# Three transposes taken from TensorE to DMAs on SyncE's queue, weight slabs spread evenly, masks issued earlier, in a fused transformer layer

## The edit

"tr" for tiles 8 to 31, "tro" and "tr3" leave TensorE, the stream and VectorE's copies; SP issues a transposing DMA for each, of 128x1024 bf16 (256 KB) directly into the transposed tile. x1 and its statistics ("ln2x", "ln2t") come in two successive batches. The first Q and KV loads of the attention are issued ahead of the projections of group 2. Masks are put on VectorE's program in the batch whose scores they belong to, after "norm", where they came in the batch behind, ahead of "norm". The rates of the slabs change; six "gamma" fewer are in the first program.

```diff
-SLABS = (0.25, 0.75, 0.6, 0.6, 0.6)
+SLABS = (0.25, 0.4, 0.4, 0.5, 0.65)
     def tr(t):
-        qjob("tr", t)
+        if t < 8:
+            qjob("tr", t)
+        else:
+            qs.append(("trd", t))
...
+    for q in range(3):
+        qs.append(("qload", q))
+    for r in range(NB):
+        qs.append(("kvload", r))
     qs.append(("bsq", 0))
...
-    for q in range(3):
-        qs.append(("qload", q))
-    for r in range(NB):
-        qs.append(("kvload", r))
     for j in range(8):
...
-        gamma(1)
+        if j in (0, 6):
+            gamma(1)
...
             if w + 1 < NG:
-                if 0 < i < 5:
-                    out += [("wo", t + i - 1, 0), ("wo", t + i - 1, 1)]
                 if i < 4:
-                    out.append(("tro", t + i))
-                else:
-                    out.append(("tr3", t + i - 4))
+                    out += [("wo", t + i, 0), ("wo", t + i, 1)]
             out.append(("ff2", 4 * w + i // 2, i % 2))
...
-        if job[0] == "tr3":
-            return job[1] < state["ln3"]
+        if job[0] == "ff1" and job[2] == 0 and (state["ln3"] < 4 * job[1] + 4
+                                                or state["batch"] < state["ln3_at"] + 2):
+            return False
...
             elif s[0] == "ln2x":
+                end.append(("ln2t", s[1]))
+            elif s[0] == "ln2t":
                 begin.append(("rs", s))
                 end.append(("ln2n", s[1]))
...
-            for m in (n - 2, n - 1):
-                if m >= 0 and chunks[m][2] >= 4 * chunks[m][0]:
-                    steps.append(("mask", m))
             rate = RATE_P if state["proj"] else RATE
             done = fill(rate, g, pr)
...
             if q > 0 and b == 0:
                 steps.append(("norm", q - 1))
+            for m in (n, n + 1):
+                if chunks[m][2] >= 4 * g:
+                    steps.append(("mask", m))
...
+            def transpose_ln1(t):
+                g = t // 4
+                e.wait_ge(v_ln1, t + 1)
+                job = ("q", g - 2, 7)
+                e.wait_ge(*((t_q, q_no[job] + 1) if job in q_no else (t_f, f_no[job] + 1)))
+                e.dma_start_transpose(
+                    s_ln1T[g % 2][:].rearrange("p (c x) -> p c x", c=DC)[:, :, (t % 4) * 128:(t % 4 + 1) * 128],
+                    s_ln1[t % 4][:]).then_inc(m_trd[t % 4], 16)
...
                     if t >= 2:
-                        e.wait_ge(t_f, f_no[("tro", t - 2)] + 1)
-                    e.dma_start(s_otr[t % 2][:], rows(d_o, t)).then_inc(m_otr[t % 2], 16)
+                        e.wait_ge(t_f, f_no[("wo", t - 2, 1)] + 1)
+                    e.dma_start_transpose(s_oT[t % 2][:].rearrange("p (c x) -> p c x", c=DC), rows(d_o, t)
+                                          ).then_inc(m_otr[t % 2], 16)
+                elif s[0] == "ln2n":
+                    t = s[1]
+                    e.wait_ge(v_ln3, t + 1)
+                    if t >= 4:
+                        e.wait_ge(t_f, f_no[("ff1", t // 4 - 1, FC - 1)] + 1)
+                    e.dma_start_transpose(
+                        s_ln3T[:].rearrange("p (c x) -> p c x", c=DC)[:, :, (t % 4) * 128:(t % 4 + 1) * 128],
+                        s_ln3[t % 4][:]).then_inc(m_ln3[t % 4], 16)
```

More of the change, by code:

```diff
@@ L147, in plan @@
             qs.append(("bound",))
-        if j == 6:
+        if j == 5:
             qs.append(("spread",))
-        gamma(1)
+        if j in (0, 6):
+            gamma(1)
     P["qjobs"] = qjobs
@@ L188, in plan @@
             if g == NG - 1:
-                stream.append(("tro", j) if j < 4 else ("tr3", j - 4))
-                if 0 < j < 5:
-                    stream += [("wo", j - 1, 0), ("wo", j - 1, 1)]
+                if j < 4:
+                    stream += [("wo", j, 0), ("wo", j, 1)]
             stream.append(("q", g, j))
@@ L198, in plan @@
     fjobs = []
-    mms = {"tr": DC, "v": DC, "k": DC, "q": DC, "gam": 1, "tro": DC, "wo": DC, "tr3": DC, "ff1": DC, "ff2": FC}
-    cost = {"tr": 0.3, "tro": 0.3, "tr3": 0.3}
+    mms = {"v": DC, "k": DC, "q": DC, "gam": 1, "wo": DC, "ff1": DC, "ff2": FC}
     P["fjobs"] = fjobs
     steps = P["steps_a"]
-    state = {"mm": 0, "otr": 0, "tro": 0, "ln3": 0, "proj": True, "keys": True, "slab": 0.0, "budget": 0.0,
+    state = {"mm": 0, "otr": 0, "wo": 0, "ln3": 0, "ln3_at": 0, "proj": True, "keys": True, "slab": 0.0, "budget": 0.0,
              "batch": 0, "otr_at": {}}
@@ L210, in ready @@
     def ready(job, g, pr):
-        if job[0] == "tro":
+        if job[0] == "wo":
             return job[1] < state["otr"] and state["batch"] > state["otr_at"][job[1]] + 1
-        if job[0] == "tr3":
-            return job[1] < state["ln3"]
+        if job[0] == "ff1" and job[2] == 0 and (state["ln3"] < 4 * job[1] + 4
+                                                or state["batch"] < state["ln3_at"] + 2):
+            return False
         if job[0] == "ff1" and job[1] == 0:
@@ L238, in at_end @@
             elif s[0] == "ln2n":
-                state["ln3"] = s[1] + 1
+                state["ln3"], state["ln3_at"] = s[1] + 1, state["batch"]
     def after_evict(job):
@@ L262, in fill @@
             job = stream[0]
+            if job[0] == "tr":
+                steps.append(("trd", job[1]))
+                stream.pop(0)
+                continue
             if state["mm"] == 0 and not ready(job, g, pr):
@@ L273, in fill @@
             i = len(fjobs) - 1
-            c = cost.get(job[0], 1.0)
-            k = min(max(1, int(state["budget"] / c + 0.5)), mms[job[0]] - state["mm"])
+            k = min(max(1, int(state["budget"] + 0.5)), mms[job[0]] - state["mm"])
             steps.append(("fill", i, state["mm"], state["mm"] + k))
             state["mm"] += k
-            state["budget"] -= k * c
+            state["budget"] -= k
             if state["mm"] == mms[job[0]]:
@@ L283, in fill @@
                 steps.append(("evict", i))
-                if job[0] == "tro":
-                    state["tro"] = job[1] + 1
+                if job[0] == "wo" and job[2] == 1:
+                    state["wo"] = job[1] + 1
         return done
@@ L300, in loads_for_wo @@
     def loads_for_wo(g, pr):
-        while (not state["keys"] and state["otr"] < min(NT, state["tro"] + 2)
+        while (not state["keys"] and state["otr"] < min(NT, state["wo"] + 2)
                and window_ready(state["otr"] // 4, g, pr)):
@@ L429, in build_program @@
             mask_no[s[1]] = len(mask_no)
-        elif s[0] in ("ln1s", "ln2s", "ln2x", "ln4s"):
+        elif s[0] in ("ln1s", "ln2s", "ln2t", "ln4s"):
             ln_no[s] = len(ln_no)
@@ L512, in build_program @@
         r2 = contextlib.ExitStack()
-        s_otr = [sb(r2, f"s_otr{i}", [128, 1024], BF16) for i in range(2)]
         s_z = [sb(r2, f"s_z{i}", [128, 1024], F32) for i in range(2)]
@@ L534, in build_program @@
         m_otr = [sem("m_otr0"), sem("m_otr1")]
+        m_trd = [sem(f"m_trd{i}") for i in range(4)]
+        m_ln3 = [sem(f"m_ln3_{i}") for i in range(4)]
         m_xr = [sem("m_xr0"), sem("m_xr1")]
@@ L538, in build_program @@
         m_y = [sem("m_y0"), sem("m_y1")]
-        c_ones, a_cast = sem("c_ones"), sem("a_cast")
+        c_ones, p_ones, a_cast = sem("c_ones"), sem("p_ones"), sem("a_cast")
         a_sq, t_sq, v_bmax, a_brow, v_brow = (sem(n) for n in ("a_sq", "t_sq", "v_bmax", "a_brow", "v_brow"))
@@ L602, in load_x @@
                     e.wait_ge(v_ln1, t - 3)
-                elif t >= 2:
-                    e.wait_ge(a_cast, t - 1)
+                elif t == 3:
+                    e.wait_ge(a_cast, 1)
                 e.dma_start(s_xb[t % 4][:], rows(d_x, t)).then_inc(m_xb[t % 4], 16)
@@ L640, in store @@
                     e.dma_start(dst, s_stK[k % NST][:]).then_inc(m_stK[k % NST], 16)
+            def transpose_ln1(t):
[6 more added lines that the diff above has]
+                    s_ln1[t % 4][:]).then_inc(m_trd[t % 4], 16)
             for s in steps_q:
-                if s[0] == "ldx1":
+                if s[0] == "trd":
+                    transpose_ln1(s[1])
+                elif s[0] == "ldx1":
                     load_x(s[1])
@@ L709, in prog_pool @@
                 load_weights(n)
+            for k in range(2):
+                m = e.memset(s_stV[k][:], 1.0)
+            m.then_inc(p_ones, 1)
             e.dma_start(s_bv[:], d_bv).then_inc(m_bv, 16)
@@ L771, in proj @@
                     _, g, tl, half = job
-                    result_wait(e, ("tr", 4 * g + tl))
+                    if g < 2:
+                        result_wait(e, ("tr", 4 * g + tl))
+                    else:
+                        e.wait_ge(m_trd[tl], 16 * (g - 1))
                 for c in range(k0, k1):
@@ L798, in prog_pe @@
             e.wait_ge(c_ones, 1)
-            for k in range(14):
-                e.matmul(pO[0], s_ident[:], s_stV[0][:, 0:512], start=True, stop=True)
+            for k in range(10):
+                e.matmul(pO[0], s_ident[:], s_ot[0][:], start=True, stop=True)
```

(28 more changed lines are left out.)

## What the kernel has to compute

```python
x = x + layernorm(attn(layernorm(x)))      # causal, 16 heads of 64, Wq Wk Wv Wo with biases
x = x + layernorm(ffn(layernorm(x)))       # relu(x @ q(W1).T + b1) @ q(W2).T + b2

def q(W):                                  # ternary weights
    gamma = mean(abs(W))
    return clip(round(W / (gamma + 1e-5)), -1, 1)
# x: (8, 4096, 1024) f32; W1: (4096, 1024), W2: (1024, 4096)
```

## The kernel as it stood

| | |
|---|---|
| time, median of 3 | 2199.05 us (2198.36 to 2199.84) |
| profiled execution: time, span | 2205.25 us, 2203.4 us |
| busy TensorE / ScalarE / VectorE | 2065.7 / 1354.7 / 1010.3 us |
| granted TensorE clock, mean by core | 0.976 to 0.986 |
| 0 to 330 us (first program): TensorE busy; DMA share | 285.5 us; 0.86 to 0.95 |
| 330 to 880 us: TensorE busy | 495.9 of 550 us |
| 880 to 1760 us: TensorE busy; ScalarE busy | 852.6; 673.6 of 880 us |
| 1760 to 2150 us (tail): TensorE busy; DMA share | 389.9 of 390 us; 0.15 to 0.25 |

### Its profile

The page is one execution under the profiler, slowest core; times in us unless marked ns, Lnnn a source line. Parts: engine busy times, 40 slices in busy tenths (PEclk is TensorE's granted clock), DMA queues, the critical chain, the costliest instruction groups (busy, mean ns, idle before and its releaser), DMA issues.

```text
span 2203.4 us, 49359 instructions; the slowest of 8 cores (2184.6 to 2203.4 us)
## 1 busy us (share of the span) xinstructions
PE 2065.7 (94%) x17714; PEld 1052.7 (48%) x17714; DVE 1010.3 (46%) x1725; ACT 1354.7 (61%) x1638; POOL 159.2 (7%) x290
## 2 busy tenths in 40 slices
PE   5999997999988989999999999999999999999997
PEld 2443443445544544555555554555455544444443
DVE  5366774775246764433443335323533271532603
ACT  3445776778866787777777777777777703122130
POOL 2101110110001110000000000000000010000100
PEclk8899999999999999999999999999999999999999
DMA  8979999777345653432342234322432140221301
GB/s 244 261 222 265 253 276 267 201 228 205 108 154 150 180 180 122 129 89 64 110 147 84 64 93 156 87 59 77 138 112 66 38 142 29 101 72 45 108 2 67
DMA packets 163385, 297.05 MB, mean 135 GB/s; under 512 B 48080, under 2 KB 80848, under 8 KB 163152
## 3 DMA queue, kind: packets, MB, share of 16 engines
q1 hardware_dynamic: 121296, 144.18, 23.2%
q0 software_dynamic: 41856, 149.71, 21.9%
HBM read 229.34 MB, written 67.37 MB: 135 GB/s over the span
## 4 chain that ended last, share of the span: by engine, by line
PE 75%; DVE 8%; issue 6%; ACT 5%; DMA 4%; SPq 0%; DVEq 0%; ACTq 0%; POOL 0%; POOLq 0%
PE pF L913 16%; PE pF L923 12%; PE pS L842 11%; PE pO L862 10%; PE pS L923 6%; PE pS L913 5%; PE pF L792 4%; ACT s_PT L1233 4%; PE pF L786 3%; PE pF L904 2%; DMA s_kv<-KV 2%; PE pS L792 2%; DVE s_st L940 1%; DVE s_st L941 1%; PE pS L904 1%
## 5 line engine op out<-in xcount | busy, mean ns | idle before, releaser
L1233 ACT ACTIVATE s_PT<-pS,s_cneg 128x1024 bf16<-128x1024 f32 (+3 forms) x1152 | 1136.5, 1042 | 346.8 <-PE pS L842 344.3
L862 PEld LDWEIGHTS pO<-s_kv,s_PT 128*128 128x128 bf16 x8448 | 335.4, 98 | 151.4 <-issue 34.5
L842 PE MATMUL pS<-s_q,s_kv 64*128 64x512 bf16 (+3 forms) x2304 | 358.8, 369 | 46.3 <-ACT s_PT L1233 26.8
L862 PE MATMUL pO<-s_kv,s_PT 128*128 128x65 bf16 x8448 | 355.8, 194 | 17.1 <-DVE s_PT L1037 16.1
L913 PE MATMUL pF<-s_ln3T,s_w1q 128*128 128x512 bf16 x1536 | 366.8, 380 | 1.4 <-DVE s_hT L1110 1.4
L923 PE MATMUL pF<-s_w2q,s_hT 128*128 128x512 fp8e4 x1376 | 331.0, 382 | 15.3 <-DVE s_z L1094 11.9
L1110 DVE TENSOR_SCALAR s_hT<-pF,s_b1T 128x512 bf16<-128x512 f32 x160 | 120.0, 750 | 262.7 <-PE pF L913 262.0
L1173 ACT ACTIVATE s_rstd<-s_st,s_eps 128x1 f32<-128x1 f32 x128 | 37.8, 295 | 318.9 <-DVE s_st L943 318.7
L913 PEld LDWEIGHTS pF<-s_ln3T,s_w1q 128*128 128x128 fp8e4 x1536 | 135.4, 98 | 191.6 <-issue 53.3
L923 PEld LDWEIGHTS pF<-s_w2q,s_hT 128*128 128x128 bf16 x1376 | 121.9, 98 | 184.1 <-issue 64.6
L842 PEld LDWEIGHTS pS<-s_q,s_kv 64*128 64x128 bf16 x2304 | 110.5, 93 | 127.2 <-issue 83.8
(11 more groups left out here) (117 smaller groups left out, 1551.7 us busy)
## 6 DMA issues: line engine op xcount, KB each, us to landing
s_kv<-KV SPq DMA_DIRECT2D x288, 260.0 KB, 2.9
s_gbuf<-w POOLq DMA_DIRECT2D x128, 512.0 KB, 6.7
s_xb<-x SPq DMA_DIRECT2D x32, 512.0 KB, 8.5
s_xr<-x POOLq DMA_DIRECT2D x32, 512.0 KB, 5.7
X<-s_z POOLq DMA_DIRECT2D x32, 512.0 KB, 3.5
s_tb<-X POOLq DMA_DIRECT2D x32, 512.0 KB, 6.2
y<-s_y POOLq DMA_DIRECT2D x32, 512.0 KB, 3.0
KV<-s_stV SPq DMA_DIRECT2D x16, 528.0 KB, 6.2
```

Of the source, the lines that this page charges most:

```text
L842: m = e.matmul(pS[n % 2][:, par * 512 + lo:(par + 1) * 512], kv[ro, (c % 4) * 128:(c % 4 + 1) * 128], s_q[q % 3][ro, lo:512], start=True, ...
L862: m = e.matmul(pO[par][:, t * 128:t * 128 + 65], s_PT[n % 4][:, par * 512 + t * 128:par * 512 + (t + 1) * 128], kv[:, vo:vo + 65], start=( ...
L1233: e.activation(hv(s_PT[n % 4][:])[:, :, lo:512], hv(pS[n % 2][:])[:, :, lo:512], AF.Exp, bias=s_cneg[:, pr:pr + 1], scale=0.125).then_inc( ...
```

## Forecast, written ahead of the run

The prediction took TensorE to bound the kernel where the change acts. From 2199 us it took 50 for transposes and 15 for shorter waits, and added 15 for new DMA waits: 2149 us, range 2120 to 2195.

## On the chip

New time over old: 0.9646, so faster.

The kernel after takes 2121.76 us (median of 4, 2116.82 to 2124.9) against 2199.45 us (median of 4): ratio 0.9646, 95% interval 0.9627 to 0.9664, 77.7 us less. The profiled execution has a span of 2118.0 us on its slowest core, 85.4 us less than that of before.

A forecast was written before the change was run, and what follows sets the result against it.

The forecast's parts named there:

- TensorE bounds the kernel, so work taken from its stream comes off the end: Late attention and tail: TensorE busy in 853 of 880 us and all the tail; a matmul leaving its stream shortens the end.
- The transposes are worth 50 us, and the DMAs cost 15 in new waits: Whole kernel: removing 88 sets of 8 transposes saves 50 us; the 88 DMAs of 256 KB add 15 us of waits.
- the 40 us that the tail's gaps gave: Tail: a set of transposes shows as a 0.45 us gap between groups, hence 40 us for 88 sets.
- the 56 to 64 us of busy time: TensorE: 79 to 91 ns busy per transpose, 0.63 to 0.73 us a set, hence 56 to 64 us for 88.
- The 15 us: New waits from 88 transposing DMAs issued in SP's ordered queue: 15 us, mostly before 400 us and at window changes.
- 86 to 95% of the DMA engines: First third of the kernel: DMA engines already 86 to 95% busy, given as counting against the transposing DMAs.
- may shrink a little: TensorE's waits, taken as waits on x1: the 11.9 us may shrink a little; no separate size given.
- The other parts take about 15 us of waits: TensorE's waits: earlier masks, earlier loads and slower slabs, perhaps x1, together about 15 us less, by estimate.
- half of 12.1 us: TensorE's waits on K and V: earlier loads and slower slabs should take about half of the 12.1 us.
- The slower end, a wait of 1 us for each of 88 DMAs: Window starts: slow transposing DMAs delay K, V and each ff1, giving about 2225 us; slower by over 0.2%: chance 0.17.

## Review

### Why the prediction was right, and where it was wrong

The prediction was 2149 us (2120 to 2195), faster. Measured were 2121.76 us, 27 us below its middle and less than 2 us inside the range. Both halves of its sum came out too small, so that their errors add up; that the time still lies in the range is narrow.

**TensorE bounds the kernel, so work taken from its stream comes off the end: right.** TensorE was busy for 2065.7 us and then for 2009.0, and what was left for the tail became less. The main cause of the gain is that the 704 transposes left TensorE: with the transposes on DMAs alone the kernel took 2156.74 us against 2198.44, 42 us less, and on top of all the other parts they give 43 us (2164.89 to 2121.76). Up to 4 us of that may be the small changes at the program's start, which came along in these kernels: the first K projection begins 4 us earlier, and no run separates them.

**The transposes are worth 50 us, and the DMAs cost 15 in new waits: right in the balance, not in the waits.** The prediction took 50 between the 40 us that the tail's gaps gave and the 56 to 64 us of busy time. TensorE's busy time fell by 56.7 us (52 with the transposes alone), and 42 to 43 us came off the time; the prediction's 50 - 15 is 35.

- The 15 us were to be waits for the transposing DMAs, mostly before 400 us and at changes of windows. With the transposes alone these are 4.8 us in the trace, where the plain load of the attention's output had 3.4 before. Beside them the wait on K and V grew, from 12.1 to 20.5 us, most of it between 330 and 440 us; the prediction named these loads as standing behind the transposing DMAs in SyncE's queue, and no run shows that this is why. (The 86 to 95% of the DMA engines that it gave for the first third are those of 0 to 330 us; from 550 to 660 us they were 44% busy.)
- The trace of after has 18.8 us on transposing DMAs, but this is near 15 by luck. 12.5 of them are a single wait up to 589.6 us, when the attention's output is read back for the first time while the DMA engines are 95% busy. It comes mainly with the new rates of the slabs: 3.6 us with only the old slabs put back, and with plain loads 3.4 us with the old slabs and 8.9 with the new. At the changes of windows in the late attention there is none.
- The prediction took TensorE's 11.9 us on the output projection's eviction for waits on x1 that "may shrink a little". They go with the transposes: 0.9 us with these alone, and still 9.3 in the late attention with the other parts alone. Why they go is not shown.

**The other parts take about 15 us of waits: wrong, this is the term that was mis-sized.** They gave 33.6 us alone (2164.89 against 2198.44). The prediction read it from TensorE's waits on masks (16.1 us) and on K and V (12.1), taking half of each. With the other parts alone the wait on masks is nearly gone (0.7 us), that on K and V halved as forecast (6.6), and a row that the prediction left out, TensorE's wait on the exponents, fell from 26.8 to 19.5 us (in the late attention from 10.8 to 1.1).

- Taken from the kernel after, the larger part is x1 and its statistics in two batches together with the earlier masks: put back together they cost 22 us (2143.97 us), x1 alone 9 (2130.3), the masks alone 3 and within the interval (2124.61). The step that failed is that the waits were priced row by row, and the exponents' row not at all, where one chain of engines ties them. x1 with its statistics takes VectorE 3.0 us against a batch of 2.6 us; ScalarE waits for it ahead of the exponents, TensorE waits for the exponents (12.2 us in the late attention with x1 in one batch, 0.4 us in after), and masks that stand behind that chain are late as well (7.2 us there when both are old, 0.6 with the old masks alone).
- The early loads of K, V and Q, for which half of 12.1 us was counted with the slower slabs, gave nothing: 2119.6 us without them.
- The slabs' even rate takes 12.3 us of VectorE's waits for slabs out of the stretch from 180 to 330 us, and the wait on K and V is 11.3 us with it and 35.8 without. Yet it is worth 2 us, within the interval (2123.31 us without it): of the 347 matmuls by which TensorE is ahead at 550 us, counted by weight loads, 278 are lost again by 660 us, where the DMA engines are 95% busy (63% with the old slabs). The later end of the quantization, which leaves 32 more matmuls to the tail by the program's order, would account for 7 us given back; that was only argued.
- Put back, x1 and the masks explain 22 of the 35 us between after and the transposes alone. The other 13, known to about 8 us, came only with the slabs and loads old as well; which of them, and how, stays open.

**The slower end, a wait of 1 us for each of 88 DMAs, did not come.** (The prediction's own terms make it 2222 us, not 2225.) The DMAs landed in 4.4 to 8.0 us (medians by kind), and TensorE was kept by four of the waits on them.

### What to carry to other kernels

Where TensorE is busy nearly all the time, small transposes on it can go to DMAs. Here 42 to 43 us of 52 to 57 us of busy time came off the kernel. The DMAs took 4.4 to 8.0 us to land (medians by kind), so the use has to come later than that; the distance was not varied. When a new wait shows on a moved transfer, look whether something else filled the DMA engines there, as the slabs did here. Waits between engines that work in program order form chains, so look for the one engine whose chain outlasts a batch (here 3.0 us of x1 and statistics in 2.6 us). A wait in the trace is not a price: with the masks late again 12.8 us of waits came back, and the kernel was 3 us slower; with the old slabs K and V were waited for by 24 us more, and it was 2 us slower. Two parts that shorten the same chain hide each other when they are put back one at a time, so put them back in pairs too.

### What the runs showed of the hardware

- A transposing DMA occupies SyncE's queue for 1.22 us in the usual case, against 0.32 us for a plain one; the first of the attention's outputs took 5.8 us to issue and 16.5 us to land.
- The kernel after moves 92,416 packets under 512 B more than before (140,496 against 48,080) for its 88 transposing DMAs, 1050 each, which for 262,144 bytes is 250 B a packet. The time of the queue's packets rose from 23.2% of 2203.4 us to 32.0% of 2118.0, by 167 us of all 16 engines. If the whole rise is put down to the 88, with the 32 plain loads that went set off, that is 1.9 us for each, an estimate; with the transposes alone (30.9% of 2147.2 us) it is 1.7 us.
- The attention's output, 256 KB of the same DRAM rows, landed in 3.0 us with a plain DMA in the kernel before and in 4.4 us with a transposing one (medians of 32). The Trainium skill, page "Advanced Engine Details and Errata", section "X-Bar Transpose (TRN2)", says that transposing DMAs are as fast as regular ones. By these medians, the time of a single transfer in a kernel with other traffic, they are not, and 0.9 of the 1.4 us is the longer issue (1.22 against 0.32 us); how much the two kinds move at best is not shown here.
